# Slice stage in fp16 with its weights turned by DMA, and a middle chain on pairs of heads

### What does this kernel compute?

```python
x = layernorm(x)                                             # 3125 x 256
fx_mid, x_mid = heads(x @ W_fx + b_fx), heads(x @ W_x + b_x) # 8 heads x 3125 x 64
w = softmax((x_mid @ W_slice + b_slice) / clip(temperature, 0.1, 5.0))   # over 64 slices
slice_token = einsum('hnc,hng->hgc', fx_mid, w) / (w.sum(over n) + 1e-05)
q, k, v = slice_token @ W_q, slice_token @ W_k, slice_token @ W_v
attn = softmax(einsum('hgc,hkc->hgk', q, k) * 64 ** -0.5)
out_slice = einsum('hgk,hkc->hgc', attn, v)
out = einsum('hgc,hng->hnc', out_slice, w)                   # back to 3125 x 512
return x_before + out @ W_out + b_out
```

### What was edited?

- Logits: the normalized rows are first split into fp16 halves on ScalarE and GpSimd; both halves are turned in fp16, and three fp16 products for each half of the 256 features (high by high, high by low, low by high) replace one fp32 product. The folded weights are stored as two fp16 halves.
- Slice weights: TensorE no longer turns them, and ScalarE no longer copies them. SyncE issues one DMA transposition a tile, from SBUF to SBUF, of 128 x 1024 fp16 values (256 KB); the halves' four buffers come free when it has landed.
- Orders: the loops over tiles are written out. `gather_slices` runs 4 tiles behind the logits (before, 3), the softmax's division 2 behind on GpSimd and the halves of the weights 3 behind; on GpSimd the call order in a pass is `weight_lows(p-3)`, `row_lows(p+2)`, `quotient(p-2)`, where it was `row_lows(q)`, `weight_lows(q-2)`, `quotient(q-1)`.
- Middle: heads go in pairs over 128 partitions with block diagonal operands. `W_q W_k^T` is multiplied during the slice stage, `v W_out` is formed while the attention's softmax runs, and the softmax's division is applied at the end, where the results leave PSUM. ScalarE and VectorE share the copies.

```diff
+    LAG = 4
+    X_SLOTS, HALF_SLOTS, E_SLOTS = 3, LAG + 3, 3
...
-    wxs_dram = nc.dram_tensor("wxs_scratch", (P, KC, HG), F32, kind="Internal").ap()
+    wxs_dram = nc.dram_tensor("wxs_scratch", (P, 2, KC, HG), F16, kind="Internal").ap()
...
+        w_tr = r.take([P, 2 * PAIRS, T * P], F16)
+        f_wp = r.take([P, R, 2, HG], F16)
+        f_wh, f_wl = f_wp[0:TN, :, 0, :], f_wp[0:TN, :, 1, :]
...
+            for t in range(R, R + LAG):
+                load_f(t)
+            for t in range(T):
+                sp.wait_ge(wl_ready, t + 1)
+                sp.dma_start_transpose(w_tr[:, :, t * P:(t + 1) * P], f_wp[:, t % R].rearrange("p h c -> p (h c)")).then_inc(wT_in[t % R], 16)
+                if t + R + LAG == LAST:
+                    sp.wait_ge(x1_stored[0], 16 * (CH + 1))
+                if t + R + LAG < T:
+                    load_f(t + R + LAG)
...
-            pool.dma_start(wxs_dram, wxs_o).then_inc(fold_stored, 16)
+            ch_.link(pool.tensor_copy(wxs_half[:, 0], wxs_o))
...
+            for cleared in (bfx4, wv_two, g_two, g_blocks, v_blocks, a_blocks):
+                pool.memset(cleared, 0.0).then_inc(mid_clear, 1)
...
+
+            def row_lows(t):
                 pool.wait_ge(xh_ready, t + 1)
...
-
...
+                                   ).then_inc(xl_ready, 1)
+
+            def quotient(t):
                 pool.wait_ge(rs_ready, t + 1)
...
-                    pool.wait_ge(wl_ready, t - R + 1)
...
+                    pool.wait_ge(wl_ready, t - E_SLOTS + 1)
+                j = t % E_SLOTS
...
-                    quotient(q - 1, (j - 1) % R)
-
-            for q in range(2 * R):
-                halves(q, q % R)
-            with pool.Fori(2, CH) as i:
-                for j in range(R):
-                    halves(R * i + j, j)
-            for q in range(R * CH, T + 2):
-                halves(q, q % R)
+                if t >= R:
+                    pool.wait_ge(wT_in[t % R], 16 * (t // R))
+                pool.tensor_tensor(f_wl[:, t % R, :], f_w[:, t % E_SLOTS, :], f_wh[:, t % R, :], ALU.subtract).then_inc(wl_ready, 1)
+
+            row_lows(0)
+            row_lows(1)
+            for p in range(T + 3):
+                if p >= 3:
+                    weight_lows(p - 3)
+                if p + 2 < T:
+                    row_lows(p + 2)
+                if 2 <= p < T + 2:
+                    quotient(p - 2)
 
...
+            def turn_f(t):
+                pe.wait_ge(xl_ready, t + 1)
+                if t > 0:
                     pe.wait_ge(f_xT_ready, t)
+                for half, x_half in enumerate((f_xh, f_xl)):
+                    for kc in range(KC):
+                        last = pe.transpose(xt16[:, half * KC + kc, 0:TN], x_half[:, t % HALF_SLOTS, kc * P:(kc + 1) * P], ident16[0:TN, 0:TN])
+                last.then_inc(f_xt_done, 1)
+
+            def logits(t):
+                pe.wait_ge(f_xT_ready, t + 1)
+                if t >= 2:
+                    pe.wait_ge(sub_ready, t - 1)
+                to = ps[0:TN, (4, 7)[t % 2], :]
                 for kc in range(KC):
-                    last = pe.transpose(ps[:, 5, kc * TN:(kc + 1) * TN], f_xn[:, j, kc * P:(kc + 1) * P], ident[0:TN, 0:TN])
-                last.then_inc(f_xt_done, 1)
-
-            def logits(t, j):
-                pe.wait_ge(f_xT_ready, t + 1)
-                if not isinstance(t, int) or t >= 2:
-                    pe.wait_ge(sub_ready, t - 1)
-                to = ps[0:TN, 4 if j % 2 == 0 else 7, :]
-                for kc in range(KC):
-                    pe.matmul(to, f_xT[:, j, kc, :], wxs[:, kc, :], start=(kc == 0), stop=False)
+                    for a, b in ((0, 0), (0, 1), (1, 0)):
+                        pe.matmul(to, f_xT[:, t % 2, a, kc, :], wxs[:, b, kc, :], start=(kc + a + b == 0), stop=False)
                 pe.matmul(to, f_ones3, bxs, start=False, stop=True).then_inc(lg_done, 1)
...
+            def gather_slices(t):
...
+                first, last_ = t == 0, t == LAST
+                x_high, x_low = f_xh[:, t % HALF_SLOTS, :], f_xl[:, t % HALF_SLOTS, :]
...
-                    pe.matmul(ps[:, k, 0:C], high, f_xl[:, j, :], start=False, stop=False)
-                    last = pe.matmul(ps[:, k, 0:C + 1], low, f_xh[:, j, 0:C + 1], start=False, stop=last_)
+                    high, low = f_wh[:, t % R, k * P:(k + 1) * P], f_wl[:, t % R, k * P:(k + 1) * P]
+                    pe.matmul(ps[:, k, 0:C + 1], high, x_high[:, 0:C + 1], start=first, stop=False)
+                    pe.matmul(ps[:, k, 0:C], high, x_low, start=False, stop=False)
+                    last = pe.matmul(ps[:, k, 0:C + 1], low, x_high[:, 0:C + 1], start=False, stop=last_)
...
-                    pe.wait_ge(wT_ready, t)
-                for half, w in enumerate((f_wh, f_wl)):
-                    for k in range(PAIRS):
-                        last = pe.transpose(wt16[:, half * PAIRS + k, 0:TN], w[:, j, k * P:(k + 1) * P], ident16[0:TN, 0:TN])
-                last.then_inc(wT_done, 1)
-
-            def slice_pass(p, j, front=True, back=True):
...
+            turn_f(0)
+            for p in range(T + LAG):
+                if p == 2:
+                    pe.wait_ge(qk_in, 32)
+                    pe.transpose(ps[0:D, 6, 0:D], wq, ident[0:D, 0:D])
+                    pe.transpose(ps[0:D, 6, D:2 * D], wk, ident[0:D, 0:D]).then_inc(mid_pe, 1)
+                if p == 3:
+                    pe.wait_ge(mid_dve, BY_DVE["qkT"])
+                    for part in (TOP, BOTTOM):
+                        last = pe.matmul(ps[part, 6, 2 * D:3 * D], wqkT[:, 0:D], wqkT[:, D:2 * D], start=True, stop=True)
+                    last.then_inc(mid_pe, 1)
+                if p == LAG:
+                    pe.wait_ge(sq_done[1], T)
+                    pe.wait_ge(mid_dve, BY_DVE["g"])
+                if p >= LAG:
+                    gather_slices(p - LAG)
+                if p < T:
+                    logits(p)
+                if p + 1 < T:
+                    turn_f(p + 1)
+
+
+            pe.wait_ge(mid_w_in, 16 * (PAIRS + 5))
+
...
+            pe.wait_ge(mid_dve, BY_DVE["s2"])
+            turn_s(2, (7, 0))
+            pe.wait_ge(mid_act, BY_ACT["s3"])
+            turn_s(3, (7, 0)).then_inc(mid_pe, 1)
+
+            def tokens(k):
+                pair, to = slice(k * P, (k + 1) * P), ps[:, 2 + k // 2, k % 2 * P:(k % 2 + 1) * P]
+                for kc in range(KC):
+                    pe.matmul(to, wfx[:, kc, pair], sT[:, kc, pair], start=(kc == 0), stop=False)
+                return pe.matmul(to, bfx4[:, pair], nr4, start=False, stop=True)
+
+            pe.wait_ge(mid_dve, BY_DVE["nr4"])
+            for half, name in enumerate(("low", "high")):
+                pe.wait_ge(mid_act, BY_ACT[f"sT_{name}"])
+                pe.wait_ge(mid_dve, BY_DVE[f"sT_{name}"])
+                tokens(2 * half)
+                tokens(2 * half + 1).then_inc(mid_pe, 1)
+
+            for half, name in enumerate(("low", "high")):
+                pe.wait_ge(mid_act, BY_ACT[f"tok_{name}"])
+                pe.wait_ge(mid_dve, BY_DVE[f"tok_{name}"])
+                pe.matmul(ps[:, 4 + half, 0:P], g_two, tokT[:, 2 * half:2 * half + 2, :].rearrange("p k g -> p (k g)"),
+                          start=True, stop=True).then_inc(mid_pe, 1)
+            for half in range(2):
+                pe.matmul(ps[:, (7, 0)[half], 0:P], wv_two, tokT[:, 2 * half:2 * half + 2, :].rearrange("p k g -> p (k g)"),
+                          start=True, stop=True).then_inc(mid_pe, 1)
+            for half, name in enumerate(("low", "high")):
+                pe.wait_ge(mid_act, BY_ACT[f"gT_{name}"])
+                pe.wait_ge(mid_dve, BY_DVE[f"gT_{name}"])
+                for k in (2 * half, 2 * half + 1):
+                    last = pe.matmul(ps[:, 1, k * G:(k + 1) * G], g_blocks[:, k, :], tokT[:, k, :], start=True, stop=True)
+            last.then_inc(mid_pe, 1)
+
+            for half, name in enumerate(("low", "high")):
+                pe.wait_ge(mid_act, BY_ACT[f"vT_{name}"])
+                pe.wait_ge(mid_dve, BY_DVE[f"vT_{name}"])
+                for k in (2 * half, 2 * half + 1):
+                    to = ps[:, 2 + half, k % 2 * C:(k % 2 + 1) * C]
+                    last = pe.matmul(to, v_blocks[:, k, :], wo[:, k, :], start=True, stop=k > 0)
+                    if k == 0:
+                        pe.matmul(to, f_first_row, bo, start=False, stop=True)
+                last.then_inc(mid_pe, 1)
+            pe.wait_ge(mid_act, BY_ACT["a_exp"])
             for k in range(PAIRS):
...
+                for part in (TOP, BOTTOM):
...
             last.then_inc(mid_pe, 1)
...
-                last = pe.matmul(to, osT[:, h * G:(h + 1) * G], wo[:, h, :], start=True, stop=h > 0)
-                if h == 0:
-                    pe.matmul(to, f_ones_row[:, 0:G], bo, start=False, stop=True)
-            last.then_inc(mid_pe, 1)
...
-            def f_turned(t, j):
+            def f_turned(t):
                 act.wait_ge(f_xt_done, t + 1)
```

(195 more changed lines are left out.)

260 lines of the change are left out of this document (106 added, 154 removed).

### What does the profiler show before the change?

The page is one execution under the profiler, slowest core; times in us unless marked ns, Lnnn a source line. Parts: engine busy times, 40 slices in busy tenths (PEclk is TensorE's granted clock), DMA queues, the critical chain, the costliest instruction groups (busy, mean ns, idle before and its releaser), DMA issues.

```text
span 701.1 us, 14153 instructions
## 1 busy us (share of the span) xinstructions
PE 644.1 (92%) x3955; PEld 462.4 (66%) x3955; DVE 372.0 (53%) x1021; ACT 291.3 (42%) x640; POOL 151.6 (22%) x214
## 2 busy tenths in 40 slices
PE   3988989999999999999999999999599999966893
PEld 3776877677777777777766666666246666644793
DVE  3658957775666666675222334333477767622231
ACT  2234656776666666665221000010156666611000
POOL 3270200000111101111120111101256666610141
PEclk9789999999999999999999999999789999985697
DMA  6232343001111111111274332123511100100262
GB/s 148 78 85 85 82 56 93 21 20 34 46 45 37 33 40 44 44 38 30 58 182 128 89 88 66 51 58 88 164 42 29 30 29 22 30 1 0 72 195 71
DMA packets 40479, 44.75 MB, mean 64 GB/s; under 512 B 9026, under 2 KB 36505, under 8 KB 40373
## 3 DMA queue, kind: packets, MB, share of 16 engines
q1 hardware_dynamic: 34069, 29.71, 15.8%
q0 software_dynamic: 6368, 14.51, 8.1%
HBM read 27.61 MB, written 16.54 MB: 63 GB/s over the span
## 4 chain that ended last, share of the span: by engine, by line
PE 83%; DVE 4%; issue 3%; DMA 2%; SPq 2%; POOL 2%; ACT 1%; DVEq 0%; POOLq 0%; ACTq 0%
PE ps L858 38%; PE ps L1005 6%; PE ps L776 6%; PE ps L762 6%; PE ps L796 5%; PE ps L768 5%; PE ps L1099 5%; DMA work<-in_x 2%; PE ps L996 1%; PE ps L1013 1%; SPq L380 1%; PE ps L1015 1%; PE ps L1014 1%; PE ps L752 1%; PE ps L1021 1%
## 5 line engine op out<-in xcount | busy, mean ns | idle before, releaser
L858 PE MATMUL ps<-y,adj 125*125 125x512 f16 x1250 | 302.0, 379 | 1.7 <-ACT adj L1159 1.7
L858 PEld LDWEIGHTS ps<-y,adj 125*125 (+1 forms) x1250 | 160.5, 136 | 76.7 <-ACT adj L1159 1.9
L1159 ACT ACTIVATE adj<-ps 128x500 f16<-128x500 f32 (+1 forms) x156 | 117.6, 758 | 58.4 <-PE ps L796 57.6
L1560 DVE SCALAR_TENSOR_TENSOR work<-ps,rcnt,work 125x256 f32<-125x256 f32 x100 | 48.2, 482 | 88.3 <-PE ps L858 51.9
L1390 DVE TENSOR_TENSOR work<-work,low_t 128x512 f16<-128x512 f16 x157 | 65.9, 420 | 24.0 <-PE ps L796 21.9
L1189 ACT ACTIVATE ps<-work 125x256 f32<-125x256 f32 x50 | 20.2, 405 | 124.1 <-DVE work L1560 124.1
L796 PEld LDWEIGHTS ps<-work 128*128 128x128 f16 x628 | 49.4, 98 | 29.7 <-DVE work L1391 0.7
L653 POOL DMA_DIRECT2D y_scratch<-work x24 | 12.9, 537 | 247.9 <-DVE work L1358 247.9
L1391 DVE TENSOR_TENSOR work<-work,key_t 128x500 f16<-128x500 f16 x157 | 64.5, 411 | 0.0
L796 PE MATMUL ps<-work 128*128 128x125 f16 x628 | 62.3, 221 | 0.1
L776 PE MATMUL ps<-wl,work 128*125 128x256 f32 x200 | 54.8, 398 | 6.2 <-DVE y L1358 5.8
(11 more groups left out here) (191 smaller groups left out, 767.6 us busy)
## 6 DMA issues: line engine op xcount, KB each, us to landing
work<-in_x SPq DMA_DIRECT2D x50, 112.0 KB
work<-xr_scratch SPq DMA_DIRECT2D x50, 112.0 KB
adj<-x_scratch SPq DMA_DIRECT2D x50, 112.0 KB
xr_scratch<-work POOLq DMA_DIRECT2D x25, 125.0 KB, 2.3
x_scratch<-work POOLq DMA_DIRECT2D x25, 125.0 KB, 2.2
out<-adj POOLq DMA_DIRECT2D x25, 125.0 KB, 2.3
y_scratch<-work POOLq DMA_DIRECT2D x24, 125.0 KB, 2.2
xr_scratch<-work SPq DMA_DIRECT2D x25, 112.0 KB
```

What stands on the lines that cost most here:

```text
L858: last = pe.matmul(ps[0:TN, j % AGG_BANKS[k], :], adj[0:TN, t, bass.ds(TN * n, TN)], y[0:TN, t, :], start=(t == 0), stop=(t == LAST))
L1159: act.activation(adj[:, :, bass.ds(g * SUB * D5, SUB * D5)].rearrange("p s (q d) -> p q s d", q=SUB), ps[:, BANK[q % GC], 0:SUB * KEYS].re ...
L1560: last = dve.scalar_tensor_tensor(out=o, in0=ps[0:TN, j % AGG_BANKS[k], half * C:(half + 1) * C], scalar=rcnt[0:TN, bass.ds(n, 1)], in1=o, ...
```

### How fast was the old version?

| What | Before |
|---|---|
| profiled execution, span | 702.59 us, 701.1 us |
| PE, DVE, ACT, POOL busy over the span | 92%, 53%, 42%, 22% |
| logits matmuls of the tiles (`L1005`), one tile each, start at | 544.04, 548.29, 552.54, ... (every 4.25 us) |
| PE pieces of one tile: `L996` turn, `L1005` and `L1006` logits, `L1021` turn of the weights | 0.36, 1.77, 0.35, 0.44 us |
| DVE, one tile: `L1692`, `L1699`, `L1702`, `L1707`, `L1708`, `L1709` | 595, 691, 692, 686, 172, 203 ns |
| ACT, one tile: `L1273`, `L1277`, `L1283`, `L1289`, `L1293` | 379, 625, 412, 622, 1011 ns |
| POOL, row halves (`L700`) | 637 ns |
| slice stage, first DVE operation to start of the sums' normalization | 502.12 to 617.73 us |
| granted TensorE clock, 540 to 600, 620 to 640, 640 to 650 us | 1.00, 0.63, 0.50 |
| DMA in 670 to 685 us (output stage) | 192 GB/s, share 0.67 |

### Faster or slower?

Faster: a run takes 4.9% less time than it did.

The changed kernel took 671.61 us (median of four executions, 665.27 to 677.73), the kernel before, run beside it, 701.02 us. The ratio is 0.951 with a 95% interval of 0.941 to 0.961.

A forecast was written before the change was run, and what follows sets the result against it. GpSimd was expected to pace the slice stage at 3.6 us a tile; 13 us saved there and 15 us in the middle gave 700.4 - 13 - 15 = 672 us, stated as 674 us, range 660 to 696 us.

The forecast's parts named there:

- The total: Whole kernel: 700.4 - 13 - 15 = 672 us, stated as 674 us, range 660 to 696 us.
- What paces the slice stage: Slice stage: GpSimd's three operations, 2.8 us, plus ScalarE's 0.62 us copy and handovers set a 3.6 us period.
- TensorE's need: Slice stage: with fp16 logits and no turning of the weights, TensorE needs about 3.2 us a tile, so another engine paces.
- Slice stage: 25 tiles save 0.65 us each, 16 us; less 2 to 3 us for the lead-in, 13 us saved.
- the lead-in: Start of the slice stage: longer, since a row is split before it is turned; gives 2 to 3 us back.
- The rival, 5.5 us a tile and 718 us in all: Slice stage: unpriced DMA transposition sets the pace, 149 us against 116; chance of slower by over 1% was 0.12.
- Middle: Middle stage: 36 us falls to about 21 us, 15 us saved, through fewer products, steps and copies.
- the products at the lower clock: Middle stage: remaining fp32 products counted at TensorE's lower clock, within the total of about 21 us.
- Outputs: Output stage, 34.5 us: keeps its products, with no saving in the sum.

### Why was the prediction nearly right, and where it missed?

The main cause of the gain is the shorter middle stage, and the second is the cheaper tile of the slice stage. Of the 37.1 us between the profiled spans, the middle gives 20.1 (36.0 to 15.9 us) and the slice stage 12.8 (119.0 to 106.1 us). With the old middle alone put back behind the new slice stage, the middle took 37.1 us and the kernel 687.4 us, where the changed one takes 665.6 and the kernel before, run beside it, 700.4.

- **The total.** 674 us was forecast, with a range of 660 to 696; the median of four executions is 671.6 us, and the two executions on which the ratio rests took 665.6 us, 8 us under the forecast. That the median came within 3 us is in part luck. The gain was summed as 28 us and the traces show 37.1: the saving in the middle was 5 us too small, and the outputs' 2.9 us were missing.
- **What paces the slice stage.** The step "TensorE had no gap in 4.25 us a tile; after the change GpSimd sets 3.6 us, as its low half of the weights now follows the division at once and waits for ScalarE's copy in between" was right. The period was 3.53 us, and that wait was 0.74 us a tile. With the rows' low half put between the two, the period fell to 3.35 us and the slice stage by 2.6 us. VectorE then set the pace.
- **TensorE's need, "about 3.2 us".** Nearly right. Its logits start every 3.53 us, with a wait of 0.23 us for GpSimd in it. In the kernel with the rows' low half put between, it had no such wait, and they start every 3.29 us. So both savings on TensorE were needed for 3.53 us: with fp32 logits put back TensorE needs 3.75 us, and the stage was 7.1 us longer; with the weights turned on TensorE it needs 3.73 us, and the stage was 3.4 us longer. Both then have a period of 3.79 us.
- **Slice stage, "16 us less 2 to 3 for the lead-in, 13".** 12.8 us were measured, and the terms missed in ways that cancel. From the first division to the last, 17.6 us were saved and not 16. The lead-in up to the first division cost 3.5 us more than before. The tail behind the last division cost another 1.3 us, which the sum did not have: the last tile's `gather_slices` ran at the lower clock, its products 0.21 us apart where they had been 0.11.
- **DMA transposition.** The rival, 5.5 us a tile and 718 us in all, did not come; no row had given it that price. A transposition of 256 KB from SBUF to SBUF lands 3.1 us after its issue (the median), within one period of 3.53 us, and no wait for it is on the chain.
- **Middle, "about 21 us, with the fp32 products at the lower clock".** A saving of 15 us was forecast and 20.1 were measured. The mis-sized term is the products at the lower clock: TensorE stood at 2.4 GHz through the new middle, but for its first 0.2 us. The old one fell to 1.2 GHz some 8 us after its start, and again 9 us after its start behind the new slice stage. The products were also priced too low for the clock that was assumed. TensorE's pieces on the new chain add to 10.4 us; by the ratio at which the old chain's pieces were measured at both clocks (8.8 and 4.8 us) they would take 19 us at the lower one, and the middle 24.6 us, an estimate, in place of 21.
- **Outputs, "keep their products".** They do, and were still 2.8 us faster (34.49 to 31.67 us), since they no longer start at the lower clock. This term was missing.
- **How much of the middle's 20 us is clock.** The old chain's TensorE pieces from 625.5 us on add to about 20 us; at the upper clock they would be about 10, an estimate. In the kernel before, with filler products that brought the clock back for the last part, pieces of 8.8 us became 4.8, the output products fell by 2.7 us, and the kernel took 691.3 us in place of 701.1. So about half of the middle's gain is the clock that the shorter chain keeps, and half the chain itself: 10 us are clock if reckoned on the old chain, and 9 on the new one (24.6 less 15.9). No run held the clock through the whole old middle in its trace, so the split remains an estimate. Why the new chain keeps the clock is open: the old one lost it also where fillers left TensorE's records without a gap.

### What carries over to other kernels?

When a change frees the busiest engine, read the new call order of every other engine: an operation placed right behind the producer of its own input pays the full round trip through the other engine, and independent work put between them hides it. In a serial stage of small products, look at the granted clock first: fewer and wider products shorten the chain, and if the clock then stays up, the chain and the stage behind it gain again, as they did here. Price such a stage at both clock levels and give both sums.

### What did the hardware show that I had not expected?

- A VectorE `tensor_scalar` on 125 x 8 values took 0.87 us instead of 0.17 us when it started inside a 1.16 us operation of GpSimd, and the two ended within 0.02 us of each other. A 125 x 256 one took 0.38 us where it started while GpSimd stood still, and 0.59 to 0.71 us on average in the kernels where it fell under GpSimd's operations. The Trainium skill, "SBUF — State Buffer", section "Who interferes with whom", says that such operations may take a port pair which VectorE and GpSimd share, and that whoever comes second waits for the whole instruction of the other. By that rule, this case's trace agrees, with the 0.87 us operation that ends with GpSimd's. The reductions of 125 x 512 values kept 0.67 to 0.69 us beside GpSimd in all kernels.
- TensorE's granted clock fell to 0.50 at about 627 us, in a stretch (620 to 628 us) in which the records show it busy in 7.93 of 8.00 us, with fp32 products of 64 columns and of one row just before the fall, and rose again under products of 512 columns. In this case the busy share of the profile alone does not tell whether the clock will stay.
- 67 fp16 products of 512 columns that nobody reads (15 at the end of the slice stage, 52 in the middle) made the kernel before about 10 us faster, 691.3 against 701.1 us (ratio 0.981 to 0.989).
